# A mixture-of-experts kernel: a fourth expert width, wide experts as a loop of two on TensorE, and three steps moved

## The chip, the cores and the metric

The kernel runs on one core of a Trainium2 chip. Times are device microseconds (us) of one execution. Profile rows name the engines PE (TensorE's matmuls), PEld (TensorE's weight loads), DVE (VectorE), ACT (ScalarE), POOL (GpSimd) and SP (SyncE). L12 is line 12 of the kernel before.

## The reference, cut to what matters

A cross-attention layer runs first; then comes a feed-forward layer with a shared expert and 32 routed experts. Of the 4096 tokens each goes to 4 experts, and an expert keeps at most `cap` = 640 of its tokens (later ones are dropped).

```python
w, idx = _gate(xf, wg)                              # 4 of 32 experts for each of 4096 tokens
pos = (jnp.cumsum(oh, axis=0) * oh).sum(-1) - 1     # place of a token in its expert's list
keep = pos < cap                                    # cap = 640
...
xe = xp[buf_tok].reshape(E, cap, DIM)               # DIM = 512
h = jax.nn.silu(jnp.einsum('ecd,edh->ech', xe, w1)) * jnp.einsum('ecd,edh->ech', xe, w3)
out = jnp.einsum('ech,ehd->ecd', h, w2) * buf_w.reshape(E, cap, 1)
y = jnp.zeros((N + 1, DIM), x.dtype).at[buf_tok].add(out.reshape(E * cap, DIM))[:N]
z = jax.nn.silu(xf @ sw1) * (xf @ sw3) @ sw2        # the shared expert
```

## The kernel before, in words

The program has three blocks, one behind the other; a block ends when all engines have ended theirs. The change touches the end of the second (attention, the routing of tokens, and the shared expert) and the third, `experts`.

**Numbers in two parts.** Every operand of an expert's products is split into a rounded high part and the rest. ACT copies the high part (`split_hi`, L305, for weights), DVE subtracts it from the original (`split_lo`, L309). A product of two matrices is then three matmuls: high x high (L61), low x high (L62), high x low (L63). A step of the sum over 128 rows takes all three.

**One expert.** `experts` loops over the 32 experts with a register `e` on TensorE, ACT and DVE (`each_expert`). For each of the widths 384, 512 and 640 there is a path of code of its own, and `by_width` branches to it by bits that were made when the tokens were counted: an expert runs at the narrowest width that holds its tokens. Here "narrow" is 384 or 512, "wide" 640. The hidden size is 512, in four chunks `hc` of 128. A *unit* is the work for one chunk at up to 512 columns (tokens): 24 matmuls for two products, with w1 into one PSUM bank and with w3 into the next. A narrow expert has 4 units, a wide one 8, two halves of 320 columns to a chunk. Three pairs of banks take turns.

- Ahead of each chunk TensorE transposes a chunk of the **next** expert's gathered tokens (`turn`, L1370: five 128 x 128 transposes into banks 6 and 7). It first waits until the chunk before has left these banks (`xT_split`): ACT copies the high part (L1440, xeT_hi), DVE takes the rest (L1475, xeT_lo). The first of these in an expert also waits for the gather of that next expert and for `o_ready` >= 5e + 2.
- Behind each unit ACT computes SiLU of the first bank (L1446), DVE multiplies it by the second (the gate, L1480), ACT copies the gate's high part (L1448), and DVE takes the rest (L1487).
- A unit from the fourth on waits for the gate of three units before, since that frees its banks.
- Then come the output products with w2, tile of 128 tokens by tile, 12 matmuls of 512 columns each. For each tile DVE multiplies by the routing weight and adds to the gathered rows `yo` (L1499). `o_ready` counts these tiles, five to an expert; where an expert has fewer, its last tile counts for those that are missing. Between them DVE subtracts for w1 and w3 of the next expert.
- ACT splits w2 of the same expert behind its second chunk's first unit; DVE subtracts for it at the same place of its own queue.

**Gathers.** POOL gathers the rows of `out` for expert `e` into `yo` (L1351), then the tokens of expert e + 2 (`ahead.gather`, L314), then scatters `yo` back tile by tile as `o_ready` rises (L1360). Each is five indirect DMAs. Slots without a token point to spare rows in the token gather, and are skipped in the gather and scatter of `out`. The gather for expert 0 stands at the end of the second block, the one for expert 1 at the start of the third. The third block begins with the transposes and splits of expert 0's tokens (L1370, L1428, L1460).

Of the kernel before, what the change touches and what calls it, by code (L numbers as in the profile page):

```python
# [14 lines left out]
P = 128  # L15
# [11 lines left out]
WIDTHS = [CAP - i * P for i in range(2, -1, -1)]  # L27
# [563 lines left out]
def attend_and_tokens(nc, k, ahead, norm_x, shared, shared_weights, x, W1, gamma, beta, b1, x1_dram, xn_dram, xnT_dram,  # L591
# [27 lines left out]
    with ExitStack() as ctx:  # L619
# [109 lines left out]
        def _(pool):  # L729
# [48 lines left out]
            ahead.gather(pool, 0)  # L778

# [491 lines left out]
def experts(nc, k, ahead, shared, tiles, out):  # L1271
# [6 lines left out]
    with ExitStack() as ctx:  # L1278
# [63 lines left out]
        def _(pool):  # L1342
            ahead.gather(pool, 1)
# [23 lines left out]
        def _(pe):  # L1367
# [10 lines left out]
            def expert(e, width):  # L1378
                units = units_of(width)
                by, per_turn = 2 * C // len(units), len(units) // C  # L1380
                now = bass.ds(e & 1, 1)
                for n, (hc, cut) in enumerate(units):
                    if n == 0:
                        pe.wait_ge(gathered, e * (16 * ST) + 32 * ST)
                        pe.wait_ge(s["o_ready"], e * ST + 2)
                    if n % per_turn == 0:
                        pe.wait_ge(s["xT_split"], e * C + C + n // per_turn)
                        turn(xe[1], n // per_turn, TURN)
                    if n == 1:
                        pe.wait_ge(s["o_ready"], e * ST + ST)  # L1390
                    elif n >= 3:
                        pe.wait_ge(s["gated"], e * (2 * C) + by * (n - 2))
                    for m in range(2):
                        if n == 0:
                            pe.wait_ge(raw_split[m], e + 1)
                        for d in range(C):
                            mm = matmul(pe, ps[:, 2 * (n % 3) + m, 0:cut.stop - cut.start],
                                        tuple(w[:, d, hc * P:(hc + 1) * P] for w in W[m]),
                                        tuple(x[:, now, d, cut].rearrange("p a n -> p (a n)") for x in xT),
                                        d == 0, d == C - 1)  # L1400
                    mm.then_inc(s["h_made"], by)
# [23 lines left out]
        def _(act):  # L1425
# [5 lines left out]
            def expert(e, width):  # L1431
# [3 lines left out]
                for n, (hc, cut) in enumerate(units):  # L1435
                    w = cut.stop - cut.start
                    if n % per_turn == 0:
# [4 lines left out]
                                 ).then_inc(s["xT_hi"], 1)  # L1442
                    act.wait_ge(s["h_made"], e * (2 * C) + by * (n + 1))
# [5 lines left out]
                    if n == per_turn:  # L1449
                        ahead.split_hi(act, e, 2)  # L1450
# [6 lines left out]
        def _(dve):  # L1457
# [8 lines left out]
            def expert(e, width):  # L1466
# [3 lines left out]
                for n, (hc, cut) in enumerate(units):  # L1470
                    w = cut.stop - cut.start
                    if n % per_turn == 0:
# [5 lines left out]
                                          ALU.subtract).then_inc(s["xT_split"], 1)  # L1478
# [10 lines left out]
                    if n == per_turn:  # L1489
                        ahead.split_lo(dve, e, 2)  # L1490
# [35 lines left out]
```

## Time and profile before

| | |
|---|---|
| median of 3 runs | 2640.49 us (2638.37 to 2641.35) |
| profiled execution | 2639.6 us, its span 2637.9 us |
| TensorE matmuls busy | 2512.6 us (95% of the span) |
| DVE, ACT, POOL busy | 1267.0 us (48%), 715.1 us (27%), 782.6 us (30%) |
| mean granted TensorE clock | 0.981 |
| first transposes of the expert stage | at 1384.42 us |
| expert 0, expert 31 | start at 1396.56 and 2594.50 us |

The span runs from the first to the last instruction; the profiled execution's own time has 1.7 us more around it. Idle time of an engine that isn't the bottleneck costs nothing by itself. A matmul's record ends later than the next one starts, since they are pipelined: the pace is read from the starts.

The widths of the 32 experts in order, from the shapes in the timeline: 640, 512, 512, 512, 512, 640, 640, 512, 384, 384, 640, 512, 384, 640, 640, 640, 384, 512, 384, 640, 384, 512, 640, 640, 640, 512, 384, 640, 640, 512, 640, 384.

### The profile page before, as it was taken

Reading aid. Unit: us, or ns where it says so; the run is one execution under the profiler, and the core shown is the slowest. Engines: PE = TensorE matmul, PEld = TensorE weight load, DVE = VectorE, ACT = ScalarE, POOL = GpSimd, SP = SyncE. Lnnn points to the kernel's source line nnn. Section 1 sums busy time; section 2 is a strip of 40 time slices with the busy share of each in tenths; the row PEclk is TensorE's granted clock in tenths of the full one; section 3 lists DMA queues with packets and bytes.
Section 4 is the critical chain, followed back from the end, with each engine's and each line's share of the span. In section 5 each row is a group of like instructions: output and inputs, shape, how many; then the busy total and the mean of one; then the engine's idle time right before and its main releaser. Section 6 shows DMA issues by size and latency. Waiting matters only on the chain. (4 is left out here: it accounts for less than half of the span.)

```text
span 2637.9 us, 31192 instructions
## 1 busy us (share of the span) xinstructions
PE 2512.6 (95%) x11384; PEld 1866.1 (71%) x11384; DVE 1267.0 (48%) x2321; ACT 715.1 (27%) x1089; POOL 782.6 (30%) x766
## 2 busy tenths in 40 slices
PE   7999999999899998999988999999999999999997
PEld 5454545455454544778777779888999898998986
DVE  2144544463635444564543445554544554545454
ACT  0121212122121212223222333333433333323332
POOL 1200111212030301102033454364544545344343
PEclk9999999999999999999998999999999999999999
DMA  4101001010101011132445455465555556455452
GB/s 166 38 17 64 17 32 48 17 64 17 64 17 64 17 64 64 64 111 82 144 134 161 148 186 172 142 191 164 172 170 159 180 159 187 143 165 173 152 182 94
DMA packets 133929, 290.49 MB, mean 110 GB/s; under 512 B 25062, under 2 KB 25062, under 8 KB 131808
## 3 DMA queue, kind: packets, MB, share of 16 engines
q1 hardware_dynamic: 89536, 181.91, 21.4%
q0 software_dynamic: 44320, 107.64, 13.0%
q8 instruction: 42, 0.69, 0.1%
q14 instruction: 31, 0.25, 0.0%
HBM read 233.54 MB, written 77.10 MB: 118 GB/s over the span
## 5 line engine op out<-in xcount | busy, mean ns | idle before, releaser
L61 PE MATMUL ps_exp<-xeT_hi,ew_hi 128*128 x1472 | 502.4, 341 | 0.0
L63 PE MATMUL ps_exp<-xeT_hi,ew_lo 128*128 x1472 | 491.0, 334 | 0.0
L62 PE MATMUL ps_exp<-xeT_lo,ew_hi 128*128 x1472 | 490.7, 333 | 0.0
L1360 POOL DMA_INDIRECT out<-yo,slots x160 | 219.7, 1373 | 291.7 <-DVE yo L1499 257.0
L63 PEld LDWEIGHTS ps_exp<-xeT_hi,ew_lo 128*128 128x128 f32 x1472 | 279.0, 190 | 13.2
L62 PEld LDWEIGHTS ps_exp<-xeT_lo,ew_hi 128*128 128x128 f32 x1472 | 280.0, 190 | 11.6
L61 PEld LDWEIGHTS ps_exp<-xeT_hi,ew_hi 128*128 128x128 f32 x1472 | 279.8, 190 | 11.4
L267 POOL TENSOR_SCALAR veps<-mv 128x4 f32<-128x4 f32 x32 | 15.1, 471 | 863.3 <-DVE mv L280 863.3
L1480 DVE TENSOR_TENSOR gate_e<-ps_exp,sil_e 128x320 f32<-128x320 f32 (+2 forms) x184 | 100.3, 545 | 337.2 <-ACT sil_e L1446 337.2
L309 DVE TENSOR_TENSOR ew_lo<-w_raw,ew_hi 128x2048 fp32r<-128x2048 f32 x98 | 224.3, 2289 | 78.0 <-ACT ew_hi L305 78.0
L848 PE MATMUL ps_att<-V,probsT 128*128 128x512 f32 x544 | 254.0, 610 | 4.5 <-ACT probsT L939 4.1
L829 PE MATMUL ps_att<-xnT,QM 128*128 128x512 f32 (+3 forms) x640 | 244.4, 531 | 0.0
L314 POOL DMA_INDIRECT xe<-xn,slots x165 | 159.0, 964 | 274.3 <-PE ps_exp L1370 221.8
L1351 POOL DMA_INDIRECT yo<-out,slots x160 | 180.6, 1129 | 137.3 <-DMA out<-yo,slots 96.2
L63 PE MATMUL ps_exp<-ew_hi,ge_lo 128*128 128x512 f32 x536 | 209.0, 390 | 0.0
L62 PE MATMUL ps_exp<-ew_lo,ge_hi 128*128 128x512 f32 x536 | 208.8, 390 | 0.0
L61 PE MATMUL ps_exp<-ew_hi,ge_hi 128*128 128x512 f32 x536 | 208.6, 389 | 0.0
L1446 ACT ACTIVATE sil_e<-ps_exp 128x320 f32<-128x320 f32 (+2 forms) x184 | 88.7, 482 | 415.4 <-PE ps_exp L63 351.9
L829 PEld LDWEIGHTS ps_att<-xnT,QM 128*128 128x128 f32 x640 | 115.3, 191 | 108.6 <-issue 101.0
L305 ACT CAST ew_hi<-w_raw 128x2048 fp32r<-128x2048 f32 x98 | 183.6, 1906 | 0.0
L848 PEld LDWEIGHTS ps_att<-V,probsT 128*128 128x128 f32 x544 | 100.9, 196 | 110.2 <-issue 104.9
L773 POOL DMA_INDIRECT slot_table<-pair,slot x128 | 132.5, 1035 | 121.5 <-DVE slot L1230 82.2
(192 smaller groups left out, 3642.0 us busy)
## 6 DMA issues: line engine op xcount, KB each, us to landing
w_raw<-in_L_ffn_w SPq DMA_DIRECT2D x98, 1024.0 KB, 5.3
XN<-in_x SPq DMA_DIRECT2D x8, 1024.0 KB, 5.3
T<-in_x SPq DMA_DIRECT2D x8, 1024.0 KB, 5.2
x<-A SPq DMA_DIRECT2D x8, 1024.0 KB, 4.2
xn<-H SPq DMA_DIRECT2D x8, 1024.0 KB, 4.3
xn2T<-T SPq DMA_DIRECT2D x8, 1024.0 KB, 4.3
xT<-xn2T SPq DMA_DIRECT2D x8, 1024.0 KB, 10.3
x1t<-x SPq DMA_DIRECT2D x8, 1024.0 KB, 6.3
```

The lines of the kernel that those rows point to most:

```text
L61: pe.matmul(out, lhsT[0], rhs[0], start=start, stop=False)
L62: pe.matmul(out, lhsT[0], rhs[1], start=False, stop=False)
L63: return pe.matmul(out, lhsT[1], rhs[0], start=False, stop=stop)
L305: act.copy(self.W[m][0][:], self.raw[m][:]).then_inc(self.raw_hi[m], 1)
L309: dve.tensor_tensor(self.W[m][1][:], self.raw[m][:], self.W[m][0][:].bitcast(F32), ALU.subtract).then_inc(self.raw_split[m], 1)
L314: pool.indirect_dma_start(out=self.xe[min(e, 1)][:, t, :], out_offset=None, in_=self.xn_dram, in_offset=bass.IndirectOffsetOnAxis(ap=self. ...
L773: pool.indirect_dma_start(out=table, out_offset=bass.IndirectOffsetOnAxis(ap=slot[:, t, j:j + 1], axis=0), in_=pair[:, t, j, :], in_offset ...
L829: mm = pe.matmul(ps[:, bank, 0:w], QM[:, c, a % GT * P:(a % GT + 1) * P], xnT[:, c, 512 * j:512 * j + w], start=(c == 0), stop=(c == C - 1))
L848: mm = pe.matmul(ps[:, O, :], probsT[:, i % 2, (t % 4) * P:(t % 4 + 1) * P], V[:, t, :], start=(t == 0), stop=(t == a % QT))
L1351: pool.indirect_dma_start(out=yo[:, t, :], out_offset=None, in_=out, in_offset=bass.IndirectOffsetOnAxis(ap=slots[:, e, t, 0:1], axis=0), ...
L1360: pool.indirect_dma_start(out=out, out_offset=bass.IndirectOffsetOnAxis(ap=slots[:, e, t, 0:1], axis=0), in_=yo[:, t, :], in_offset=None, ...
L1480: dve.tensor_tensor(gate[:, n % 2, 0:w], ps[:, 2 * (n % 3) + 1, 0:w], sil[:, n % 2, 0:w], ALU.mult).then_inc(s["gated"], by)
```

## The change

- **Widths.** A fourth, 576 columns (two halves of 288), between 512 and 640. `by_width` has one more branch for wide experts, and there is one more bit for each expert.
- **Loop of two.** In a wide expert TensorE runs the two halves of a chunk as a hardware loop over `h`, with the bank pair and the columns computed from `h`. The waits change with it: both halves of a chunk wait for the gate that only the second half waited for; in the first chunk the first half waits for `o_ready` >= 5e + 4 and the second for 5e + 5, where the first had waited for 5e + 2 only (that wait still stands ahead of the transposes). Narrow experts keep their waits.
- **Split of w2.** ACT's part moves from behind the second chunk's first unit to ahead of that unit's SiLU, right behind the copy of the transposed chunk. DVE's moves from the same place to ahead of the third chunk's first gate, right behind its subtraction for the transposed chunk.
- **Gather for expert 1.** It moves from the start of the third block to the end of the second, behind the gather for expert 0 and a wait for the shared expert's hidden products.

```diff
--- before.py
+++ after.py
@@ -24,7 +24,7 @@
 E, TOPK, NG, KEEP_G = 32, 4, 8, 4
 CAP = int(1.25 * B * S * TOPK / E)
 ST = CAP // P
-WIDTHS = [CAP - i * P for i in range(2, -1, -1)]
+WIDTHS = [CAP - 2 * P, CAP - P, CAP - P // 2, CAP]
 NW = len(WIDTHS) - 1
 N = B * S
 MASKED = -3.0e38
@@ -776,6 +776,8 @@
 
             pool.wait_ge(ahead.s["slots_loaded"], 16)
             ahead.gather(pool, 0)
+            pool.wait_ge(shared.s["sh_made"], B * G * C)
+            ahead.gather(pool, 1)
 
         @block.tensor
         def _(pe):
@@ -1340,7 +1342,6 @@
 
         @block.gpsimd
         def _(pool):
-            ahead.gather(pool, 1)
             pool.wait_ge(shared.s["y_stored"], 16 * B * G)
             pool.memset(yo[:], 0.0).then_inc(s["yo_zeroed"], 1)
             pool.wait_ge(s["yo_zeroed"], 1)
@@ -1376,29 +1377,44 @@
                 turn(xe[0], c, 2 * c)
 
             def expert(e, width):
-                units = units_of(width)
-                by, per_turn = 2 * C // len(units), len(units) // C
                 now = bass.ds(e & 1, 1)
-                for n, (hc, cut) in enumerate(units):
-                    if n == 0:
+                halves = len(units_of(width)) // C
+                part = width // halves
+
+                def products(hc, bank, cut):
+
+                    for m in range(2):
+                        if hc == 0 and halves == 1:
+                            pe.wait_ge(raw_split[m], e + 1)
+                        for d in range(C):
+                            mm = matmul(pe, ps[:, bank(m), 0:part], tuple(w[:, d, hc * P:(hc + 1) * P] for w in W[m]),
+                                        tuple(x[:, now, d, cut].rearrange("p a n -> p (a n)") for x in xT),
+                                        d == 0, d == C - 1)
+                    mm.then_inc(s["h_made"], 2 // halves)
+
+                for hc in range(C):
+                    if hc == 0:
                         pe.wait_ge(gathered, e * (16 * ST) + 32 * ST)
                         pe.wait_ge(s["o_ready"], e * ST + 2)
-                    if n % per_turn == 0:
-                        pe.wait_ge(s["xT_split"], e * C + C + n // per_turn)
-                        turn(xe[1], n // per_turn, TURN)
-                    if n == 1:
-                        pe.wait_ge(s["o_ready"], e * ST + ST)
-                    elif n >= 3:
-                        pe.wait_ge(s["gated"], e * (2 * C) + by * (n - 2))
-                    for m in range(2):
-                        if n == 0:
-                            pe.wait_ge(raw_split[m], e + 1)
-                        for d in range(C):
-                            mm = matmul(pe, ps[:, 2 * (n % 3) + m, 0:cut.stop - cut.start],
-                                        tuple(w[:, d, hc * P:(hc + 1) * P] for w in W[m]),
-                                        tuple(x[:, now, d, cut].rearrange("p a n -> p (a n)") for x in xT),
-                                        d == 0, d == C - 1)
-                    mm.then_inc(s["h_made"], by)
+                    pe.wait_ge(s["xT_split"], e * C + C + hc)
+                    turn(xe[1], hc, TURN)
+                    if halves == 1:
+                        if hc == 1:
+                            pe.wait_ge(s["o_ready"], e * ST + ST)
+                        elif hc == 3:
+                            pe.wait_ge(s["gated"], e * (2 * C) + 2)
+                        products(hc, lambda m: 2 * (hc % 3) + m, slice(0, part))
+                        continue
+                    first, second = 2 * (2 * hc % 3), 2 * ((2 * hc + 1) % 3)
+                    with pe.Fori(0, 2) as h:
+                        if hc == 0:
+                            for m in range(2):
+                                pe.wait_ge(raw_split[m], e + 1)
+                            pe.wait_ge(s["o_ready"], e * ST + ST - 1 + h)
+                        else:
+                            pe.wait_ge(s["gated"], e * (2 * C) + 2 * hc - 1)
+                        pair = h * second + (1 - h) * first
+                        products(hc, lambda m: bass.ds(pair + m, 1), bass.ds(h * part, part))
                 tiles = tiles_of(width)
 
                 def o_part(t, rows, hc):
@@ -1440,14 +1456,14 @@
                         act.copy(xT[0][:, following, c, :].rearrange("p a n -> p (a n)"),
                                  ps[:, TURN:TURN + 2, :].rearrange("p k n -> p (k n)")[:, 0:CAP]
                                  ).then_inc(s["xT_hi"], 1)
+                    if n == per_turn:
+                        ahead.split_hi(act, e, 2)
                     act.wait_ge(s["h_made"], e * (2 * C) + by * (n + 1))
                     if n >= 2:
                         act.wait_ge(s["gated"], e * (2 * C) + by * (n - 1))
                     act.activation(sil[:, n % 2, 0:w], ps[:, 2 * (n % 3), 0:w], ACT.Silu).then_inc(s["silu_made"], by)
                     act.wait_ge(s["gated"], e * (2 * C) + by * (n + 1))
                     act.copy(gs[0][:, hc, cut], gate[:, n % 2, 0:w]).then_inc(s["gate_hi"], by)
-                    if n == per_turn:
-                        ahead.split_hi(act, e, 2)
                 for m in range(2):
                     ahead.split_hi(act, e + 1, m)
 
@@ -1476,6 +1492,8 @@
                                           ps[:, TURN:TURN + 2, :].rearrange("p k n -> p (k n)")[:, 0:CAP],
                                           xT[0][:, following, c, :].bitcast(F32).rearrange("p a n -> p (a n)"),
                                           ALU.subtract).then_inc(s["xT_split"], 1)
+                    if n == 2 * per_turn:
+                        ahead.split_lo(dve, e, 2)
                     dve.wait_ge(s["silu_made"], e * (2 * C) + by * (n + 1))
                     dve.tensor_tensor(gate[:, n % 2, 0:w], ps[:, 2 * (n % 3) + 1, 0:w], sil[:, n % 2, 0:w], ALU.mult
                                       ).then_inc(s["gated"], by)
@@ -1486,8 +1504,6 @@
                     dve.wait_ge(s["gate_hi"], e * (2 * C) + by * (n + 1))
                     dve.tensor_tensor(gs[1][:, hc, cut], gate[:, n % 2, 0:w], gs[0][:, hc, cut].bitcast(F32),
                                       ALU.subtract).then_inc(s["g_split"], by)
-                    if n == per_turn:
-                        ahead.split_lo(dve, e, 2)
                 dve.wait_ge(s["weight_ready"], e + 1)
                 dve.wait_ge(s["y_gathered"], e * (16 * ST) + 16 * ST)
                 made = 0
```

## Rows read from the trace of the kernel before

**Rows 1.** TensorE's waits: line <- waited for: us in total, times, longest.

```profile
PE ps_exp L1370 <- DVE xeT_lo L1475: 28.1, 18, 2.0
```

**Rows 2.** Groups by shape, DVE, line 1480: shapes xcount | busy us, mean ns | idle.

```profile
L1480 DVE TENSOR_TENSOR gate_e<-ps_exp,sil_e 128x320 f32<-128x320 f32 x112 | 55.0, 491 | 155.0 <-ACT sil_e L1446 155.0
L1480 DVE TENSOR_TENSOR gate_e<-ps_exp,sil_e 128x512 f32<-128x512 f32 x40 | 27.6, 689 | 116.1 <-ACT sil_e L1446 116.1
```

**Rows 3.** DMA view, y gathers of experts 19 and 5: packets, MB, share.

```profile
q0 software_dynamic: 399, 1.15, 31.7%
...
q0 software_dynamic: 400, 1.20, 38.5%
```

**Rows 4.** Timeline, end of expert 9, start of 10: start, duration [idle before].

```profile
1774.75 0.39 PE L62 MATMUL ps_exp<-ew_lo,ge_hi 128*128 128x512 f32 x1
...
1777.02 0.40 PE L63 MATMUL ps_exp<-ew_hi,ge_lo 128*128 128x512 f32 x1
...
1777.72 0.39 PE L61 MATMUL ps_exp<-xeT_hi,ew_hi 128*128 x1
...
1778.24 0.31 PE L61 MATMUL ps_exp<-xeT_hi,ew_hi 128*128 x1
...
1778.61 0.75 DVE L1499 SCALAR_TENSOR_TENSOR yo<-ps_exp,weight,yo 128x512 f32<-128x512 f32 x1
...
1781.32 0.31 PE L61 MATMUL ps_exp<-xeT_hi,ew_hi 128*128 x1
```

**Rows 5.** Timeline, second and third chunk of expert 2 (width 512).

```profile
1495.83 0.60 ACT L1446 ACTIVATE sil_e<-ps_exp 128x512 f32<-128x512 f32 x1 [3.44 <-PE ps_exp L63]
1496.53 0.69 DVE L1480 TENSOR_TENSOR gate_e<-ps_exp,sil_e 128x512 f32<-128x512 f32 x1 [3.16 <-ACT sil_e L1446]
...
1497.83 1.91 ACT L305 CAST ew_hi<-w_raw 128x2048 fp32r<-128x2048 f32 x1
...
1499.77 2.29 DVE L309 TENSOR_TENSOR ew_lo<-w_raw,ew_hi 128x2048 fp32r<-128x2048 f32 x1 [1.05 <-ACT ew_hi L305]
...
1502.85 0.77 PE L1370 MATMUL ps_exp<-ident,xe 128*128 128x128 f32 x5 [1.19 <-DVE xeT_lo L1475]
```

**Rows 6.** Timeline, second and third chunk of expert 8 (width 384).

```profile
1726.66 0.49 ACT L1446 ACTIVATE sil_e<-ps_exp 128x384 f32<-128x384 f32 x1 [2.36 <-PE ps_exp L63]
1727.25 0.56 DVE L1480 TENSOR_TENSOR gate_e<-ps_exp,sil_e 128x384 f32<-128x384 f32 x1 [1.97 <-ACT sil_e L1446]
...
1733.34 0.76 PE L1370 MATMUL ps_exp<-ident,xe 128*128 128x128 f32 x5 [2.04 <-DVE xeT_lo L1475]
```

**Rows 7.** Windows of experts 8 and 9: us, PE busy, clock, DMA share, GB/s.

```profile
1716.97:1746.31 29.34, 27.30 (x153) 1.00 0.56 172
1746.31:1777.25 30.94, 28.90 (x153) 0.94 0.61 182
```

**Rows 8.** Timeline, start of expert 5, behind expert 4 (width 512).

```profile
1592.91 0.75 DVE L1499 SCALAR_TENSOR_TENSOR yo<-ps_exp,weight,yo 128x512 f32<-128x512 f32 x1 [0.49 <-PE ps_exp L63]
...
1593.11 0.39 PE L61 MATMUL ps_exp<-xeT_hi,ew_hi 128*128 x1
```

**Rows 9.** Chain that ended last, start of expert 0: start, us, what.

```profile
1396.34 0.22 issue
```

**Rows 10.** DMA view, window 1396 to 1450 us: packets, MB, share.

```profile
q8 instruction: 5, 0.08, 0.6%
```

**Rows 11.** Timeline, TensorE, start of expert 1.

```profile
1445.32 0.96 PE L1370 MATMUL ps_exp<-ident,xe 128*128 128x128 f32 x5 [2.40 <-issue]
```

**Rows 12.** Timeline, end of the second block and start of the third.

```profile
1377.82 0.95 POOL L314 DMA_INDIRECT xe<-xn,slots  x1 [0.30 <-issue]
...
1384.42 3.97 PE L1370 MATMUL ps_exp<-ident,xe 128*128 128x128 f32 x20 [9.02 <-PEq L619]
...
1388.61 1.56 DVE L1460 TENSOR_TENSOR xeT_lo<-ps_exp,xeT_hi 128x640 fp32r<-128x640 f32 x2 [0.23 <-ACT xeT_hi L1428]
```

**Rows 13.** DMA issues: engine op xcount, median us to landing.

```profile
xe<-xn,slots POOLq DMA_INDIRECT x165, 3.7
```

## The prediction

> **What bounds the kernel now.** I read the page first: TensorE (PE) is busy for all but some 125 us of the span (table above), so a change pays by shortening TensorE's stream or by closing a gap in it. The page's chain that ended last says the same for the expert stage (about 1385 us to the end): it runs along TensorE's matmuls, broken by short pieces of other engines. The view of TensorE's waits gives the largest gap of the stage: 18 waits, 28.1 us in all, of the transposes (L1370) for DVE's xeT_lo (L1475) [rows 1]. The count of L1480 by shape says who is who: 112/8 = 14 experts ran at 640 (two halves of 320), 40/4 = 10 at 512, and so 32 - 14 - 10 = 8 at 384 [rows 2]. 18 waits are one for each of the 10 + 8 narrow experts; the timeline shows none in a wide one.
>
> **The fourth width.** How many of the 14 wide experts hold at most 576 tokens? The y gather skips slots without a token, and a row has 2048 B, so 576 tokens move 1.18 MB. In windows that hold one expert's y gather, six of the 14 stay under that: experts 10, 13, 19, 22, 24, 27 with 1.06, 1.06, 1.15, 1.14, 1.10, 1.12 MB; the nearest above is expert 5 with 1.20 ([rows 3] show the fullest of the six and expert 5). Their 4 x 2 x 2 x 4 x 3 = 192 products shrink from 320 to 288 columns. What a column costs: ten steps at 512 columns take 2.27 us, 0.227 each; 21 steps at 320 take 3.08 us, 0.147 each [rows 4]. That is 0.080/192 = 0.417 ns a column. 32 columns x 0.417 ns x 192 = 2.56 us an expert, **15.4 us** for six. Would the loading of weights set the pace at 288 columns (0.133 us)? From the last output product of one expert to the first product of the next pass 0.70 us [rows 4]: one step of 0.227 and five transposes, 0.094 each with their loads. So no. The output products have 512 columns whatever the rows: nothing there.
>
> **The split of the third matrix.** In a 512-wide expert ScalarE (ACT) starts the 1.91 us split of w2 at 1497.83, while the next transposes already stand in their bank; their copy waits behind it, DVE meanwhile begins its own 2.29 us half at 1499.77, and xeT_lo comes so late that TensorE stands 1.19 us [rows 5]; at 384 columns, where a unit is shorter, 2.04 us [rows 6]. 10 x 1.19 + 8 x 2.04 is the 28.1. After the change ACT splits right behind the copy of its second chunk and DVE right behind the subtraction of its third, in time that both spend waiting now: ACT idles 3.44 us before that SiLU at 512 [rows 5] and 2.36 at 384 [rows 6], and 1.91 fit; DVE idles 3.16 and 1.97 before a gate, so 2.29 fit at 512 and make the gate 0.3 us late at 384. That gate is needed by the output products, a unit later. I take the stall as gone. Idle time counts from a matmul's modelled end (0.39 us) and the pace is 0.227, so a closed wait gives 0.16 more: 28.1 + 18 x 0.16 = **31.0 us**. If half of it came back at 384 it would be 22.
>
> **The clock.** Experts 8 and 9 run the same 153 pieces at 384; 8 takes 29.34 us at clock 1.00, 9 takes 30.94 at 0.94 [rows 7]: right behind its 2.04 us gap the clock is granted at half (1.2 of 2.4 GHz) for some 3.4 us. It happened in four of the eight (9, 16, 20, 26), behind no 1.19 us gap. Without the gaps: 4 x 1.6 = **6.4 us** gained.
>
> **The loop of two, and a wait it brings.** In the loop's first pass of the first chunk TensorE now waits for o_ready >= 5e + 4, where it waited for 5e + 2 before the transposes and 5e + 5 only before its second unit. Behind a wide expert the fourth output tile lies 12 products (2.7 us) before the end: in time. Behind a narrow one, 4 is reached only with its last tile, which counts for two or three. That bites 7 wide experts: 5, 22, 30 (behind 512) and 10, 13, 19, 27 (behind 384). Behind 384, DVE splits w3 first and adds the last tile from 1778.61 to 1779.36, but the first product started at 1777.72 [rows 4]: 1.64 us. Behind 512 the addition ends at 1592.91 + 0.75 = 1593.66, the first product started at 1593.11 [rows 8]: 0.55 us. Queued behind the wait are all products of the unit, ACT's SiLU and DVE's gate after them. The wait is followed by register work (bank pair, addresses) that the trace does not list. Bound: nothing, if it is done ahead of the wait; at most about five steps of 0.11 us, since two computed waits and a weight load took 0.22 us at the first expert [rows 9]. I take 0.55, because the code puts it behind. Loss: 3 x 1.1 + 4 x 2.2 = **12.1 us**, 8.2 without the register work. The 2.2 us gaps are like those that halved the clock in four of eight: 4 x 0.5 x 1.6 = **3.2 us** (0 to 6.4).
>
> The waits for the gate: the first half of a chunk now asks for one more finished gate than before. That gate's unit ended a whole unit earlier, 24 x 0.147 = 3.5 us, and five transposes (0.47) lie between. SiLU and gate take 0.60 and 0.69 us even at 512 columns, DVE's split 2.29 ahead of one of them [rows 5]: 3.6 at worst, hidden unless ACT or DVE slips. Branches, 8 passes in each of 14 experts: at an expert's boundary TensorE passes two branches and some ten register steps, and the 0.70 us of [rows 4] hold no gap, so its sequencer runs ahead by more than that. A pass has 24 products, 3.2 us at least, for some 15 register steps (1.6 us) and a branch: hidden, **0**. If not, see the second rival.
>
> **Code.** The order of the code is 640, 576, 512, 384 now. Five instruction packets came in the window of experts 0 and 1, 0.08 MB, and no further packet of that queue to the end; the first jump past code not yet run left 2.40 us idle [rows 10, 11]. Three paths with 272 + 164 + 152 products, each a load and a matmul, are 1176 instructions; four with loops (2 x 176 + 164 + 152) are 1336 and the register work, a seventh or more longer. I expect part of one more such stall with its clock: **2 us** lost (0 to 2.4 + 1.6 = 4).
> The Trainium skill, "Runtime: NRT & Kernel Launch", section "Instruction fetch mechanics", says that a taken branch whose target lies outside the two pages at hand stalls for a fetch, and that kernels therefore prefer unrolling; [rows 10] show 30 more experts, jumping over whole paths, without one packet more, so the trace does not agree for what has once been loaded. By that rule every change of path would pay a fetch, which is the third rival's time.
>
> **The second gather.** Now POOL issues it after the block's end; its rows land at 1396.34 and TensorE starts 0.22 us later [rows 9]. Moved ahead, it costs POOL 5 x 1.25 us before the block can end, and the block ended 6.6 us behind the last issue (1377.82 to 1384.42) [rows 12], when that gather had landed. So all engines start between 1384.07 + 3.7 (the median landing [rows 13]) and 1384.07 + 6.6, that is 1387.8 to 1390.7. Then the first expert's transposes and splits, which the gather hid, set the start: 1384.42 to 1388.61 + 1.56 is 5.75 us, plus 0.2. TensorE starts expert 0 at 1393.7 to 1396.6 instead of 1396.56: **1.5 us** gained (0 to 3). Queued behind POOL's longer block: yo's memset and first y gather, which start no later than now.
>
> **Sum.** 15.4 + 31.0 + 6.4 - 12.1 - 3.2 + 1.5 - 2.0 = 37.0 us. The profiled execution took 2639.6 us, of which the span is 2637.9; 2602.6 us after. The median shown, 2640.49, is 0.9 above that execution: **2603.5 us**, 1.4% less. Own range: 2585 (no entry loss, start 3, no code stall: 55.8 gained) to 2619 (22 for the splits, the full clock loss, start 0, code 4: 21.3).
>
> **Rivals.** (1) No entry wait shows, since it is met early or its register work is hidden and the gaps stay short: 15.3 us more gained, 2588. For it: o_ready is late only behind narrow experts; against: the rows put it 0.55 and 1.64 us behind the first product. (2) The other side: the loop starves TensorE. If at every back edge the sequencer had to restart as behind a blocked wait, six steps of 0.11, 0.65 us x 8 x 14 = 73 us are lost, 2677; it decides from 37/112 = 0.33 us a pass on. For it: addresses that were computed once for an expert are now computed in every pass. Against: boundaries cost nothing today. (3) The longer code no longer stays loaded: a 2.4 us stall at each of 32 experts, 77 us, 2680. For it: only a path of 1176 instructions is shown to stay; against: no packet ever came again. By the page named above this one is the likely case. (4) A new wait takes the place of the closed one (DVE's late gate, or xeT_lo of the fourth chunk before the output products, which has under 1 us left at 384): half of 31 + 6.4 lost, 2622.
>
> **How the numbers follow.** Forecast 0.58, (1) 0.12, (4) 0.12, (2) 0.12, (3) 0.06. A change within 0.2% (5 us) is about what a measurement of this kernel can't tell from none; of (4) and the others a few hundredths end there. Faster 0.79, same 0.04, slower 0.17. The forecast, (1) and (4) hold 0.82; from the low end of the first to a little above (4) is 2584 to 2626, the range.
>
> **What would show it.** Right: no wait of L1370 for L1475; 576 experts 2.6 us shorter; DVE's addition L1499 as the releaser of the first product in seven wide experts, 1 to 2.5 us each; POOL's ten gathers in a row before the block ends. Wrong: idle time at each second half of a unit (rival 2), packets of queue q8 beyond expert 10 (rival 3), SiLU waiting for DVE in the third unit (rival 4), or TensorE's first product of expert 0 later than 1396.6.

## The result, and the profile after

The kernel after takes 2662.37 us (median of 15 runs, 2636.65 to 2667.14), the kernel before beside it 2638.93 (15 runs, 2636.36 to 2643.40). The ratio is 1.0069, 95% interval 1.0044 to 1.0093: 0.7% slower. The forecast was 2603.5 us and its range ended at 2626. Twelve of its 15 runs lie at 2659 to 2667 and three at 2637; what that may be is taken up below.

From the page of the kernel after: the span, TensorE's row, and the DMA queue of instructions.

```profile
span 2662.8 us, 32788 instructions
...
PE 2512.9 (94%) x11384; PEld 1860.2 (70%) x11384; DVE 1263.9 (47%) x2323; ACT 712.0 (27%) x1089; POOL 771.1 (29%) x766
...
q8 instruction: 76, 1.25, 0.2%
```

TensorE is as busy as before, in a longer span. Queue q8 moved 76 packets where the kernel before has 42 (0.69 MB); of the 42 only five come in the expert stage [rows 10]; of the 76 thirty come in the window from 1500 us to the end, where the kernel before has none. TensorE's waits in the kernel after, those of the expert stage (line <- waited for: us in total, times, longest):

```profile
PE ps_exp L1371 <- issue: 44.0, 12, 9.1
PE ps_exp L1371 <- PEq L619: 13.7, 1, 13.7
...
PE ps_exp L61 <- issue: 8.3, 4, 4.1
...
PE ps_exp L61 <- DVE yo L1515: 5.2, 5, 1.9
...
PE ps_exp L1371 <- DVE xeT_lo L1476: 1.6, 1, 1.6
```

The 28.1 us of waits for xeT_lo [rows 1] are gone; the one left belongs to the start. In their place stand 16 gaps, 52.3 us, in which no engine and no transfer of data holds TensorE up. The chain that ended last, around the end of expert 7 and the start of 8 (start, us, what), and the timeline of TensorE there:

```profile
1730.55 0.76 DVE yo L1515
1731.32 8.26 issue
1739.58 1.32 PE ps_exp L1371 x5
```

```profile
1739.58 1.32 PE L1371 MATMUL ps_exp<-ident,xe 128*128 128x128 f32 x5 [9.13 <-issue]
1740.55 0.67 PE L61 MATMUL ps_exp<-xeT_hi,ew_hi 128*128 x1
```

The gap lies where TensorE branches from one expert's path to the loop's head and into another path. q8, idle in the kernel before, is at work just then (DMA view of the kernel after, window 1705 to 1740):

```profile
q8 instruction: 3, 0.05, 0.9%
```

I read these gaps as TensorE fetching code; the experiments below test it. Of the three packets two begin ahead of the gap and one in it (window 1731.3 to 1739.6: 0.7% of 16 engines, so 0.9 us). The transfers alone don't fill the 8.3 us; what holds the rest isn't shown.

Five windows of the kernel after show what this does and what it leaves alone: experts 4 and 7 (both 512), 20 (384), 14 and 28 (both 640); us, PE busy ..., clock, DMA share, GB/s:

```profile
1564.41:1599.46 35.05, 35.05 (x166) 29.04 (x164) 18.19 (x20) 12.78 (x15) 16.67 (x16) 1.00 0.55 183
1692.81:1739.58 46.77, 37.64 (x165) 30.84 (x165) 18.19 (x20) 12.78 (x15) 16.69 (x15) 0.90 0.44 138
2187.28:2214.39 27.11, 27.11 (x154) 25.51 (x153) 15.13 (x19) 11.93 (x15) 11.71 (x13) 1.00 0.51 171
1950.52:2000.97 50.45, 46.89 (x273) 44.23 (x272) 21.32 (x29) 15.08 (x23) 16.66 (x16) 0.93 0.46 136
2498.05:2542.01 43.96, 43.96 (x273) 41.53 (x272) 21.35 (x29) 15.07 (x23) 16.66 (x16) 1.00 0.51 154
```

Where nothing is fetched, a narrow expert is shorter than before (27.11 us at 384 against 29.34 [rows 7]), a 640 one takes 43.96 as before, and TensorE has no gap at all. Where code is fetched, the same work takes 11.72 us more (7 against 4) or 6.49 (14 against 28): a gap, and a stretch at half clock behind a gap. In 7 the stretch stands at its start, behind the 4.22 us gap ahead of it (clock 0.50 from 1692.81 to 1697), and the gap of 9.13 at its end; in 14 the gap is 3.56.

POOL's ten gathers stand in a row, as forecast, the block ends 5.0 us behind the last one's issue, and TensorE starts expert 0 at 1394.86, against 1396.56. These times alone can't carry the forecast's 1.5 us: two kernels of the table below that leave the gathers where they were (the loop of two alone, and the 512 path twice by parity) start expert 0 at 1391.65 and 1391.74, since their first gather comes 5 us earlier too. Counted from the first gather's issue, expert 0 starts 23.16 us later in the kernel after and 24.39 before (1372.17 to 1396.56): 1.2 us earlier (timeline of the kernel after, POOL and then TensorE):

```profile
1371.70 1.69 POOL L314 DMA_INDIRECT xe<-xn,slots  x1 [5.60 <-DMA slots<-slot_table]
...
1383.71 0.94 POOL L314 DMA_INDIRECT xe<-xn,slots  x1 [0.30 <-issue]
```

```profile
1388.71 4.50 PE L1371 MATMUL ps_exp<-ident,xe 128*128 128x128 f32 x20 [13.66 <-PEq L619]
1394.86 1.33 PE L1371 MATMUL ps_exp<-ident,xe 128*128 128x128 f32 x5 [1.64 <-DVE xeT_lo L1476]
```

### The profile page after: what moved, and what is told of

Same layout as the page of the kernel before. It is cut to its first block and busy times, and to the rows that moved or that the text cites. A ratio compares the mean times of both kernels' runs of the same rounds, so it can differ in the third digit from the quotient of the medians.

```text
span 2662.8 us, 32788 instructions
## 1 busy us (share of the span) xinstructions
PE 2512.9 (94%) x11384; PEld 1860.2 (70%) x11384; DVE 1263.9 (47%) x2323; ACT 712.0 (27%) x1089; POOL 771.1 (29%) x766
## 5 line engine op out<-in xcount | busy, mean ns | idle before, releaser
L61 PE MATMUL ps_exp<-xeT_hi,ew_hi 128*128 x1472 | 502.8, 342 | 13.5 <-issue 8.3
L1498 DVE TENSOR_TENSOR gate_e<-ps_exp,sil_e 128x320 f32<-128x320 f32 (+3 forms) x184 | 98.8, 537 | 358.7 <-ACT sil_e L1464 358.7
L1352 POOL DMA_INDIRECT yo<-out,slots x160 | 169.2, 1058 | 153.2 <-DMA out<-yo,slots 113.3
L62 PE MATMUL ps_exp<-ew_lo,ge_hi 128*128 128x512 f32 (+1 forms) x536 | 209.0, 390 | 0.0
L61 PE MATMUL ps_exp<-ew_hi,ge_hi 128*128 128x512 f32 (+1 forms) x536 | 208.8, 390 | 0.0
L63 PE MATMUL ps_exp<-ew_hi,ge_lo 128*128 128x512 f32 (+1 forms) x536 | 208.8, 390 | 0.0
L1464 ACT ACTIVATE sil_e<-ps_exp 128x320 f32<-128x320 f32 (+3 forms) x184 | 87.5, 476 | 422.0 <-PE ps_exp L63 318.1
```

What stands on the lines that cost most here:

```text
L61: pe.matmul(out, lhsT[0], rhs[0], start=start, stop=False)
L62: pe.matmul(out, lhsT[0], rhs[1], start=False, stop=False)
L63: return pe.matmul(out, lhsT[1], rhs[0], start=False, stop=stop)
L1352: pool.indirect_dma_start(out=yo[:, t, :], out_offset=None, in_=out, in_offset=bass.IndirectOffsetOnAxis(ap=slots[:, e, t, 0:1], axis=0), ...
L1498: dve.tensor_tensor(gate[:, n % 2, 0:w], ps[:, 2 * (n % 3) + 1, 0:w], sil[:, n % 2, 0:w], ALU.mult).then_inc(s["gated"], by)
```

## The experiments

The theory: TensorE's loop over the experts no longer stays loaded, so a change of path fetches code. The rival: the loop of two, or the waits that came with it, hold TensorE up. "Instructions" below are those of TensorE's loop in the built program, a product counted as its load and its matmul: 1262 in the kernel before, 1551 in the kernel after (1548 in the first of the quoted expectations). All ratios are to the kernel before on the same chip, whose medians were 2637.7 to 2639.1. The theory took several forms as it went; the letters in the quoted expectations are explained in them.

| kernel | instructions | median us | ratio, 95% interval | q8 packets |
|---|---|---|---|---|
| before | 1262 | 2638.9 | | 42 |
| after | 1551 | 2662.4 | 1.0069 [1.0044, 1.0093] | 76 |
| after with three widths | 1114 | 2615.5 | 0.9908 [0.9892, 0.9925] | 44 |
| after, output products shared | 1425 | 2598.8 | 0.9848 [0.9832, 0.9865] | 45 |
| before, dead code behind the paths | 1550 | 2644.5 | 1.002 [1.001, 1.003] | 43 |
| before, split moved | 1262 | 2603.0 | 0.9866 [0.9849, 0.9882] | 42 |
| split moved, 512 path twice, by parity | 1612 | 2663.9 | 1.01 [1.0083, 1.0117] | 97 |
| the same, by half of the experts | 1613 | 2686.7 | 1.0183 [1.0162, 1.0203] | 103 |
| three widths and loop, dead code | 1553 | 2631.2 | 0.9967 [0.9954, 0.9979] | 46 |
| before, fourth width written out | 1845 | 2737.0 | 1.0362 [1.0342, 1.0382] | 114 |
| before, loop of two alone | 1114 | 2657.0 | 1.0075 [1.0058, 1.0091] | 44 |
| before, gather moved alone | 1262 | 2635.7 | 0.9991 [0.9982, 1.0] | 42 |
| shared, first wait as before | 1425 | 2590.5 | 0.9822 [0.9809, 0.9836] | 45 |
| after, loop 64 instructions later | 1551 | 2645.4 | 1.002 [1.0003, 1.0036] | 62 |
| after, 128 later | 1551 | 2605.5 | 0.9873 [0.9856, 0.9889] | 46 |
| 512 path twice by parity, 128 later | 1612 | 2604.9 | 0.9872 [0.9856, 0.9889] | 46 |
| after, 192 later | 1551 | 2657.8 | 1.0071 [1.0054, 1.0089] | 71 |
| after, 256 later | 1551 | 2675.9 | 1.0108 [1.0057, 1.016] | 77 |

**Less code, the same loop.** The kernel after with the three widths of before:

```diff
-WIDTHS = [CAP - 2 * P, CAP - P, CAP - P // 2, CAP]
+WIDTHS = [CAP - i * P for i in range(2, -1, -1)]
```

> The changed kernel with the three widths of before (384, 512, 640); the loop of two, the moved splits and the moved gather stay. TensorE's code for the expert loop is then 1114 instructions instead of 1548. Theory A (the longer code no longer stays loaded; each fetch stalls TensorE): no packet of queue q8 beyond the first experts, and some 2608 us, that is before less 31 for the splits, less 6.4 for the clock, plus some 8 for the wait at the start of wide experts. Theory B (the loop of two, with its register work and its waits, slows wide experts): the loop is still there for all 14 wide experts, so 2660 us or more, slower than before.

2615.5 us, no packet beyond 1485 us. That is 47 us less than the kernel after and 7.5 above theory A's figure: the seven entry waits and the clock behind them cost 13.1 us where the theory took 8, and experts 0 to 2 take 123.7 us where those of the kernel with the split alone (below) take 120.2. And with all four widths, but the output products, which the 576 and 640 paths have in common, once behind both:

```diff
-        def by_width(eng, words, body, low=0, high=NW):
+        def by_width(eng, words, body, low=0, high=NW, tail=None):
...
                 by_width(eng, words, body, mid + 1, high)
+                if tail:
+                    tail()
```

> The changed kernel with all four widths, but TensorE's output products of the two wide widths are one piece of code behind both (with 128 rows in the last tile for either), so that its loop has 1425 instructions instead of 1548. Theory A: what is over the limit in the changed kernel may fit now; if it does, no packet of q8 after the first experts and 15.4 us less than three_widths, some 2593 us. If 1425 is still too long, packets go on and it stays near 2640 to 2660. Theory B: no change from the changed kernel, 2660.

2598.8 us, no packet beyond 1477. The loop of two, its waits, the branches to four paths and the six narrower experts are all there; without the fetches the kernel is 4.7 us below the forecast of 2603.5. The rival falls.

**Is it the length?** The kernel before with 143 transposes in the loop behind the paths, under a condition that never holds:

```diff
+                if idle:
+                    with eng.If(e == E):
+                        idle()
```

> The kernel before, with 143 transposes of code behind TensorE's paths that no expert ever runs, so that its loop has as many instructions as in the changed kernel (about 1550). Nothing else differs. Theory A: packets of q8 go on through the stage and it is 30 to 60 us slower than before. Theory B: as before, 2640, since nothing that runs has changed.

2644.5 us: one longer jump in the first expert (53.27 us against 48.76), then no packet. A loop as long as that of the kernel after stayed loaded, so "too long" in that simple form is wrong.

**The split alone** (the diff's lines for ACT and DVE, in the kernel before):

> The kernel before with the split of w2 alone moved, on ACT and DVE. The prediction's terms 31.0 and 6.4: 37 us less than before, 2602, no wait of the transposes for xeT_lo. A theory that something else takes the place of that wait: 2620 or more.

2603.0 us, 35.7 less than the 2638.7 of before beside it; from expert 2 on every 512 expert takes 35.05 and every 384 one 27.1 (the last 26.9).

**Code that is run.** The split alone, with a second copy of the 512 path on TensorE. Odd and even experts take different copies:

```diff
-                by_width(eng, words, lambda width: body(e, width))
+                def path(width):
+                    if copies and width == 512:
+                        with eng.If((e & 1) == 1):
+                            body(e, width)
+                        with eng.Else():
+                            body(e, width)
+                    else:
+                        body(e, width)
+
+                by_width(eng, words, path)
```

> The kernel before with the moved split of w2, no loop of two and three widths; the path for 512 columns stands twice in TensorE's code, and odd and even experts take different copies. The work is that of the kernel with the split alone (2603.0 us); TensorE's loop is 1612 instructions, and all of them are run within any ten experts. Theory A2 (what counts is the code that is really run, and between 1425 and 1550 run instructions it no longer stays loaded): packets of queue q8 go on through the stage, 10 to 40 us are lost, 2613 to 2643. Theory C (a hardware loop inside a path is needed for it: its back edges, with long code around them, make code come again): no packets beyond expert 3, 2603 to 2610.

2663.9 us, 97 packets: 61 us above the same work in one copy, and above theory A2's range too. No part of the change but the split is in it, and it shows the same packets and the same loss. The kernel before with the fourth width written out says the same:

> The kernel before with the fourth width alone, all paths written out: TensorE's loop is 1845 instructions, all of them run, no inner loop. The narrower products give 15.4 us against the kernel before (2638.7). Theory A2: more code than in the kernel after, so packets through the whole stage and a loss as in the kernel after (some 47 us beside three widths) or above it: 2665 to 2720. Theory C: no inner loop, so nothing is lost: 2621 to 2628.

2737.0 us, above even the range that the theory gave. This was the way to get the fourth width without a loop of two: it costs 98 us. Theory C needs a loop of two inside a long loop. The next kernel has both:

> The kernel after with three widths (2615.5 us, loop of two in the 640 path) and 217 transposes that never run behind the paths, so that TensorE's loop has 1553 instructions as that of the kernel after has 1551, of which 1118 are run. Theory A2: the run code is short, no packets beyond expert 3, 2616 to 2624 (one longer jump in the first pass). Theory C: loop and length together are there, packets go on through the stage as in the kernel after, 2630 to 2680.

2631.2 us: above the theory's range, and in the rival's by time but not by its means. 13.7 us go in the first three experts (52.47, 47.11 and 37.74 us against 49.43, 39.13 and 35.10), then no packet comes. So a loop of two and that length together don't bring the packets either. And the loop of two alone:

> The kernel before with the loop of two alone (three widths, split of w2 and second gather where they were). Both theories: no packets beyond expert 3; the loop costs only its wait at the entry of seven wide experts, 3 x 1.0 + 4 x 2.1 = 11.5 us, and up to 3 us of clock: 2648 to 2654. If back edges or the waits for the gate cost anything by themselves, 640 experts that follow a wide one are longer than 43.96 us.

2657.0 us, 3 above the range; 640 experts behind wide ones take 43.97 as before, those behind 512 about 45.0, behind 384 46.1 or, with a drop of the clock, 47.6. What is above the range lies at the start, where packets still come (to 1484 us): experts 1 and 2 take 40.42 and 38.04 against 38.09 and 36.40.

Then the second copy by halves, `e < E // 2` for the parity:

> As the kernel with two copies of the 512 path taken by odd and even experts (2663.9 us, packets throughout), with the same code but for the condition: experts 0 to 15 take one copy, 16 to 31 the other, so that within each half of the stage no more is run than in the kernel with the split alone (1262 instructions, 2603.0 us). Theory A2 (code that is run by turns must fit): no packets beyond expert 3 but for one or two stalls at expert 17, the first that takes the other copy; 2603 to 2616. Rival (the length of the loop from its first to its last run instruction counts): packets throughout, 2650 to 2670.

2686.7 us, above both ranges. Up to expert 15 it runs the 1262 instructions of the kernel with the split alone, yet its packets begin again with expert 8, the first at 384, whose path lies behind the unused copy (DMA view of this kernel, windows 1485 to 1710 and 1710 to 2010, the second ending before the second copy is first used):

```profile
q8 instruction: 1, 0.02, 0.0%
...
q8 instruction: 17, 0.28, 0.4%
```

So it isn't how much is run either: where the code lies counts. 1550 with dead code stays loaded, 1551 doesn't, 1613 with an unused copy doesn't.

**The place.** The bytes of q8 by its packets give 0.69 MB / 42 = 16.4 KB for a packet. I take a packet for a block of code; a loop of a given length then lies in one block more or less by where it begins. The next kernels test that. Each is the kernel after with transposes of the identity on TensorE ahead of the expert loop, where it waits for tokens; one transpose is two instructions. ACT and DVE, which have a fourth path too, run what they run in the kernel after:

```diff
+            for _ in range(32):        # 64, 96, 128 in the others
+                pe.transpose(ps[:, TURN, 0:P], ident[:], ident[:])
             pe.wait_ge(gathered, 16 * ST)
```

> The kernel after with 32 more transposes of the identity on TensorE (64 instructions), run once ahead of the expert loop, where TensorE waits for expert 0's tokens: nothing else in the loop changes, but it begins 64 instructions later in the code. Theory E (edge: a loop stays loaded if the 256-instruction blocks that it lies in, and the one read ahead behind them, are at most eight, and the kernel after, 6.1 blocks long, lies so that it reaches into one too many): the shift takes it off the edge, some 46 packets, none beyond expert 3, 2598 to 2606. Rival (length: the 1551 instructions are too many wherever they lie): 70 to 80 packets, most runs 2657 to 2672.

> The same with 64 transposes, 128 instructions. Theory E: as with 64, since seven of eight places in a block would do: 2598 to 2610 (the 64 transposes may delay the first expert by a few us). Rival (length): 2657 to 2675.

64 instructions: 2645.4 us, a miss of the forecast, with packets up to expert 12 and then none. 128 instructions: 2605.5, 57 us less than the kernel after (2662.4), with the expert loop unchanged to the instruction, and although the added transposes start expert 0 7.9 us later (1402.76 against 1394.86). Windows of this kernel for experts 4 and 7 (512), 20 (384), 14 (640) and 24 (576):

```profile
1558.19:1593.24 35.05, 35.05 (x165) 29.04 (x164) 18.20 (x20) 12.78 (x15) 17.08 (x16) 1.00 0.59 184
1682.26:1717.31 35.05, 35.05 (x166) 29.04 (x165) 18.20 (x20) 12.78 (x15) 14.15 (x13) 1.00 0.50 167
2142.69:2169.79 27.10, 27.10 (x153) 25.51 (x152) 15.18 (x19) 11.92 (x15) 11.68 (x13) 1.00 0.52 172
1920.53:1964.49 43.96, 43.96 (x273) 41.53 (x272) 21.32 (x29) 15.07 (x23) 16.66 (x16) 1.00 0.50 154
2291.14:2332.44 41.30, 41.30 (x274) 38.20 (x273) 20.79 (x29) 14.59 (x23) 16.82 (x16) 1.00 0.53 167
```

Experts 7 and 14, which took 46.77 and 50.45 us, take 35.05 and 43.96: TensorE has no gap in any of the five. Its waits:

```profile
PE ps_exp L1376 <- PEq L619: 13.8, 1, 13.8
PE ps_exp L61 <- DVE yo L1517: 9.8, 7, 1.9
PE ps_exp L1371 <- issue: 2.5, 1, 2.5
```

The 16 gaps of 52.3 us are one of 2.5, as in the kernel before [rows 11]. The seven entry waits are left. The same shift under the two copies by parity:

> The kernel with two copies of the 512 path, taken by odd and even experts (2663.9 us, 97 packets), with 64 transposes (128 instructions) ahead of the loop. Its loop has 1612 instructions, 6.3 blocks. Theory E: from a place off the edge it lies in seven blocks, and stays loaded: some 44 packets, 2603 to 2612. Rival (length): 2660 to 2670, packets throughout.

2604.9 us against 2663.9: 59 us for the place alone. Last, shifts by 192 and by 256 instructions:

> The kernel after with 96 more transposes of the identity ahead of the expert loop: it begins 192 instructions later. If its place within a 256-instruction block decides, 192 may lie clear of the edge as 128 does: some 46 packets, none beyond expert 3, 2605.5 and up to 8 us more for 32 further transposes at the start: 2605 to 2614. If a shift only helps by what runs ahead of the loop, the same. So this one bounds the clear stretch; above 2640 it ends before 192.

> The same with 128 transposes, 256 instructions, a whole block. If the place within a block of 256 decides, the loop lies as in the kernel after: 70 to 80 packets through the stage, most runs 2657 to 2685 (the transposes themselves 0 to 15 us of it). If what helped was only that more code or time lies ahead of the loop, it stays loaded: some 46 packets, 2605 to 2620.

192 brings the packets back (71, 2657.8 us), 256 wholly: 77 packets, 2675.9 us, and the waits "L1371 <- issue" of this kernel are those of the kernel after, twelve of at most 9.1 us:

```profile
PE ps_exp L1371 <- issue: 43.0, 12, 9.1
```

In most experts the two fetch at the same places (in 5, for example, 6.4 and 26.7 us into it in the kernel after, 6.6 and 26.4 here). The 13.5 us between their medians are the start: 128 transposes put expert 0 at 1409.32, 14.5 us later, and from there to the last product it takes 1251.4 us, the kernel after 1254.1. A shift by 256 is no shift: the place within 256 instructions decides. The clear stretch is narrower than the forecast of seven places in eight; of the four places tried (0, 64, 128, 192) one is clear, at 64 and 192 the packets stop after experts 12 and 20, and at 0 they go on to expert 25. So the place sets how long the fetching lasts. Why it ends in the middle of the stage, with the code unchanged, no run here shows.

**The small terms.** The gather moved alone:

> The kernel before with the second gather moved alone. By the prediction's term the expert stage starts 1.5 us earlier (0 to 3): 2637.2, 2635.7 to 2638.7. If the gather's landing was hidden anyway: 2638.7. A longer second block that delays the stage: above 2640.

3.0 us less, with an interval (0 to 4.8 us) that holds both the forecast's 1.5 and nothing. In its profile expert 0 starts 23.12 us behind the first gather's issue, 1.3 earlier than before. And the best of all, shared output products with the first pass's wait put back:

```diff
-                            pe.wait_ge(s["o_ready"], e * ST + ST - 1 + h)
+                            pe.wait_ge(s["o_ready"], e * ST + 2 + (ST - 2) * h)
```

> The kernel after with output products shared by the two wide paths (2598.8 us) and the loop's first pass waiting for o_ready >= 5e + 2 again, as the kernel before did, the second for 5e + 5. If the entry gaps of the seven wide experts (3 x 1.03 + 4 x 2.12 = 11.6 us) are that wait alone, they vanish: 2586 to 2589, no row of PE's products waiting for yo. If what costs at the entry is the loop's register work behind the wait, half of it stays: 2592 to 2595.

2590.5 us, 1.8% less than before: 8.3 less than with the later wait, between the two forecasts. In the two profiles the seven experts are 4.6 us shorter; the rest lies in executions without a profile and is not explained. Behind 512 the gap is gone (expert 5: 43.97). Behind 384 1.75 of 2.13 us stay, and the timeline of this kernel at the start of expert 10 says why:

```profile
1760.40 2.28 DVE L309 TENSOR_TENSOR ew_lo<-w_raw,ew_hi 128x2048 fp32r<-128x2048 f32 x1
...
1761.21 0.71 PE L1373 MATMUL ps_exp<-ident,xe 128*128 128x128 f32 x5
...
1763.42 0.39 PE L61 MATMUL ps_exp<-xeT_hi,ew_hi 128*128 x1 [1.51 <-DVE yo L1521]
```

DVE's split of w3 for this expert ends at 1762.68; in the trace's records TensorE's sequencer passes its wait at 1762.71, four register steps follow from 1762.82 to 1763.31, and the first product starts 0.74 behind the split. The loop waits for both matrices (`raw_split[m]` for both m) ahead of its first product, where the kernel before waited for w3 only behind the 12 products with w1. The row names the addition to yo because that ended last, at 1763.34; the sequencer was past its wait for it by then (1763.00).

## Why the prediction was wrong

The step that failed is **Code**: "I expect part of one more such stall with its clock: 2 us lost (0 to 2.4 + 1.6 = 4)." Measured: experts 0 to 2 took 134.5 us in the kernel after and 120.2 in the kernel with the split alone, 14.3 for loading; experts 3 to 31 took 1120.0 us against 1067.7 with the loop 128 instructions later, 52.3 for fetching again. That is 67 us in place of 2, and the 65 between them are the miss (2602.6 forecast for the profiled execution, 2664.7 measured, 62; the other terms gave some 2 more than forecast). With the loop 128 later experts 0 to 2 take 120.4: there the whole term is nearly nothing, within its range. The 52.3 of gaps in the waits view and this 52.3 agree by chance: the first holds the start's stalls, the second the clock.

The argument under that step was that no packet had come again in 30 experts of the kernel before. That shows that 1262 instructions at their place stay loaded; it says nothing on how much more would, or from where. Rival (3) named the mechanism, at 2680 us and a chance of 0.06, and its sign came: packets beyond expert 10. It was right that the code no longer stays, wrong that every expert pays: experts 26 to 31, of all paths, pay nothing, and single stalls reach 9.1 us where I had 2.4. So its 2680 lies near the measured 2662 in part by luck: fewer stalls, and longer ones.

The other terms, from the kernel after moved by 128 instructions, each expert measured from its first transposes to those of the next:

- **Width**: 43.97 to 41.30 us, 2.67 x 6 = 16.0 (forecast 15.4).
- **Split**: 36.41 to 35.05 at 512, 29.35 to 27.11 at 384; 10 x 1.36 + 8 x 2.24 = 31.5 (31.0). Nothing took its place, so rival (4) is out.
- **Clock**: four narrow experts took 30.94, none does now: 4 x 1.6 = 6.4 (6.4).
- **Entry wait**: 3 x 1.05 behind 512 and 4 x 2.13 behind 384, 11.7 (12.1); the clock halved behind two of the four, 2 x 1.5 = 3.1 (3.2). Rival (1) is out. Its cause was half seen: with that wait put back, the split of w3 and 0.7 us of register steps behind it keep 1.75 of the 2.13. The forecast's row had the split in front of the addition, and the step still named only the addition.
- **Loop**: 640 experts take 43.96 with it, 43.97 without. Rival (2), 73 us, is out: behind the first entry, back edges and register work are hidden.
- **Start** (kernel after): 1.2 us earlier, counted from the first gather (1.5); 1.3 in the kernel with the gather alone.

Without the start these sum to 16.0 + 31.5 + 6.4 - 11.7 - 3.1 = 39.1, forecast 37.5. From expert 0's start to the last product the kernel before takes 1227.1 us, the one moved by 128 instructions 1187.7, 39.4 less, and the kernel after 1254.1, 27.1 more, which is the 39.1 less the 66.6 for code. That the moved kernel's 2605.5 us lies so near the forecast of 2603.5 is in part luck: its transposes start expert 0 6.2 us later than before, and the kernel before beside it took 2637.7 where the forecast began at 2640.5. Within the expert stage every term but the code was sized right, and the code was worth more than all of them.

What stays open: why three runs of 15 of the kernel after take 2637 us and one of ten of the kernel moved by 64 takes 2627.6. They were timed without a profile. At places near the edge the packets can stop for good (after expert 12 with 64 instructions), which would do it; this is argued, not shown.

A replay on paper of the order in which the paths are run, with blocks of 256 instructions, eight of them kept, the oldest dropped first, and the block behind the one entered read too, gives 62, 62 and 76 packets in the expert stage for the two-copy kernels and the fourth width written out, with the loop's start taken at 208 within a block, a value that was chosen and not measured; measured 60, 66 and 77 (97, 103 and 114 less the 37 ahead of the stage). The sizes in it are those of the Trainium skill, "Runtime: NRT & Kernel Launch", section "Instruction fetch mechanics": TensorE's instruction store holds 2048, a FIFO filled in blocks of 256. For the kernel after the same replay gives 7 where 39 came, so it is an estimate that fits three kernels and not the fourth. Which code is dropped, and when, stays open. The same section's rule, that a taken branch out of the two pages at hand stalls, does not hold here once code is loaded: the kernel moved by 128 instructions branches over whole paths for 30 experts without a packet.

## What to carry to other kernels

A loop whose body is chosen by branches has a budget of code: count the instruction queue's packets in the steady part of the stage, and when a change adds code to a loop, treat "none so far" as knowledge of the present length and place only. Before giving up such a change, share code that its paths have in common, or try other places for the loop: here these were worth 64 and 57 us, the second at one of the four places tried. And when units become passes of a loop, list every wait that moves ahead of the first pass, not the one in the diff's foreground alone.

## What the runs showed of the hardware

- TensorE keeps a loop of 1551 or 1612 instructions loaded from one place in the code; from another it fetches again up to expert 25 (1551) or to the last (1612): 2605.5 against 2662.4 us, 2604.9 against 2663.9. Moved by 256 instructions, the loop of 1551 fetches as if unmoved (77 and 76 packets).
- One fetch at a change of path held TensorE for up to 9.1 us (expert 8), against 2.40 for the first jump in the kernel before [rows 11], and the clock was granted at half behind it (0.50 from 1739.58 to 1741): the five transposes took 1.32 us there against 0.71 at full clock (the timeline at expert 10 above).
- Code that is not run counts by where it stands: an unused copy of 350 instructions (1612 less 1262) between two paths brought the packets, 143 and 217 transposes that are never run, two instructions each, behind the last path did not. Each was tried at one place of the loop.
